# A two-layer graph network kernel: the second layer summed over node and relation before the relation product, with TensorE doing a step's relation products ahead of its sums

## Chip, cores and metric

The kernel runs on one core of a Trainium2 chip. The metric is the device time of one execution in microseconds (us). Lower is better. All data are float32 in HBM; the work is done by TensorE (PE, its weight loads shown as PEld), VectorE (DVE), ScalarE (ACT), GpSimd (POOL) and the DMA queues, which SyncE (SP) and GpSimd feed.

## The reference, cut to what matters

There are N = 12500 nodes of D = 256 features and E = 212500 edges, sorted by destination, each with one of R = 16 relation types and a weight.

```python
h = jnp.maximum(_layernorm(x), 0.0)
x = x + attention(h, Wq, bq, Wk, bk, Wv, bv, Wo, bo, src, dst)      # 8 heads, segment softmax over dst
h = jnp.maximum(_layernorm(x), 0.0)
all_msg  = einsum('nf,rfo->rno', h, weight)                          # 16 products of 256x256 for each node
msg      = all_msg[type, src] * edge_weight
gate     = sigmoid(einsum('nf,rf->rn', h, gate_weight))[type, src]
x = x + relu(segment_sum(msg * gate[:, None], dst))
```

The second layer can be written in two orders. The messages can be made for every node and relation and then summed over edges (the kernel before), or the scaled rows h[src] can be summed over the edges of each pair of destination node and relation, and the sum multiplied by that relation's matrix (the changed kernel). The result is the same up to rounding.

## The kernel before, in words

Four stages follow each other, each with a barrier behind it.

- `project`: layer norm, keys and values for 98 tiles of 128 nodes (`TILES` = 98), and lists of the edges turned so that 128 edges of a column lie on 128 partitions.
- `attend`: 119 blocks (`BLOCKS`) of up to 14 columns of 128 edges. GpSimd gathers `kv_rows[src]` (L842), VectorE makes the scores (L863, L877), TensorE expands the queries (L1033) and sums the weighted values by one-hot matrices (L1043).
- `messages`: for each of 98 node tiles the attention output, residual and layer norm, and then 16 relation products. An operand is split into a high and a low part of type float32r, and a product is high x high + high x low + low x high, for each half c of the 256 features (L1397, with 512 output columns). ScalarE (L1327) and VectorE (L1255) scale the products by the gate and SP stores 16 x 256 values for each node to `msg_rows`. The small work of the next tile lies among them (L1375 turns the attention rows, L1382 is the output product, L1389 turns the hidden rows).
- `collect`: 119 blocks. GpSimd gathers rows of `msg_rows` (L1500), one indirect DMA for each of 1661 columns of 128 edges; VectorE makes a one-hot with the edge weight (L1525); TensorE sums (L1562, float32, two passes shown for each product) and adds what the block before hands on (L1568); ScalarE takes the sums (L1550), VectorE adds the residual (L1518).

`attend_any` and `collect_any` are for edge lists that don't fit the fast path; with this input their bodies are skipped.

Within a stage every engine walks through its own program in order, and semaphores join them; what stands first in an engine's loop body must be released before anything behind it can start.

Of the kernel before, what the change touches and what calls it, by code (L numbers as in the profile page):

```python
# [53 lines left out]
QG = [4, 4, 4, 2]  # L54
assert LAST_B == 9
# [6 lines left out]
            "any_total_out", "any_grouped_c", "any_added", "any_q_taken", "any_q_out")  # L62

LIST_SEMS = ("src_in", "weight_in", "rows_in", "scratch_out", "scratch_in", "prev_in", "list_stores")
# [50 lines left out]
def build(nc, x, src, dst, etype, eweight, wq, bq, wk, bk, wv, bv, wo, bo, wrel, wgate, out):  # L115
# [9 lines left out]
    msg_rows = dram("msg_rows", [N * R, D], F32)  # L125
# [6 lines left out]
    with ExitStack() as whole:  # L132
        def keep(name, shape, dt):
# [4 lines left out]
        ident = keep("ident", [P, P], F32)  # L138
        iota_row = keep("iota_row", [P, P], F32)
        iota_col = keep("iota_col", [P, 1], F32)  # L140
        eps = keep("eps", [P, 1], F32)
        src_idx = keep("src_idx", [P, BLOCKS, B], I32)
        msg_idx = keep("msg_idx", [P, BLOCKS, B], I32)
        weight = keep("weight", [P, BLOCKS, B], F32)
        local = keep("local", [P, BLOCKS, B], F32)
        new_run = keep("new_run", [P, BLOCKS, B], F32)
        not_first = keep("not_first", [P, BLOCKS, B], F32)
        not_last = keep("not_last", [P, BLOCKS, B], F32)
        base = keep("base", [P, BLOCKS], I32)
        low_base = keep("low_base", [P, BLOCKS], I32)  # L150
        low_shift = keep("low_shift", [P, BLOCKS], F32)
        is_last = keep("is_last", [P, BLOCKS], F32)
        irregular = keep("irregular", [P, 1], I32)
        carry_row = keep("carry_row", [P, BLOCKS], F32)
        w_q = keep("w_q", [P, C, D], F32)
        b_q = keep("b_q", [1, D], F32)
        ones_row = keep("ones_row", [1, P], F32)

        w_o = keep("w_o", [P, C, D], F32)
        b_o = keep("b_o", [P, D], F32)  # L160
        gate_w = keep("gate_w", [P, C, R], F32)
        late_in = whole.enter_context(nc.semaphore("late_in"))

        project(nc, list_sems, x, src, dst, etype, eweight, wq, bq, wk, bk, wv, bv, hT_rows, kv_rows, run_flags, local_rows,
                end_rows, fault_rows, ident, iota_row, iota_col, eps, src_idx, msg_idx, weight, local, new_run, not_first, not_last, base,
                low_base, low_shift, is_last, carry_row, irregular, w_q, b_q, ones_row)
        attend(nc, hT_rows, kv_rows, run_flags, local_rows, agg_rows, ident, iota_row, iota_col, src_idx, local, new_run,
               not_first, not_last, base, is_last, carry_row, w_q, b_q, ones_row, wo, bo, wgate, w_o, b_o, gate_w, late_in)
        attend_any(nc, any_sems, hT_rows, q_rows, w_q, b_q, ones_row, kv_rows, agg_rows, max_rows, irregular, ident, iota_row, iota_col, src_idx, local, base)
        messages(nc, x, agg_rows, w_o, b_o, wrel, gate_w, x1_rows, msg_rows, ident, eps)  # L170
        collect(nc, msg_rows, x1_rows, iota_row, msg_idx, weight, local, base, low_base, low_shift, out)
        collect_any(nc, any_sems, msg_rows, x1_rows, acc_rows, irregular, ident, iota_row, iota_col, msg_idx, weight, local,
                    base, out)


def project(nc, sems, x, src, dst, etype, eweight, wq, bq, wk, bk, wv, bv, hT_rows, kv_rows, run_flags, local_rows, end_rows,
            fault_rows, ident, iota_row, iota_col, eps, src_idx, msg_idx, weight, local, new_run, not_first, not_last, base,
            low_base, low_shift, is_last, carry_row, irregular, w_q, b_q, ones_row):
    with ExitStack() as ctx:
# [6 lines left out]
        def sem(name):  # L186
            return ctx.enter_context(nc.semaphore(name))

# [22 lines left out]
        type_rows = sb("type_rows", [BLOCKS, P * B], I32)  # L211
        weight_rows = sb("weight_rows", [BLOCKS, P * B])
        place_rows = sb("place_rows", [BLOCKS, P * B])
        src_f_rows = sb("src_f_rows", [BLOCKS, P * B])
        msg_f_rows = sb("msg_f_rows", [BLOCKS, P * B])
# [10 lines left out]
        low_first = sb("low_first", [P, BLOCKS])  # L226
        tmp = sb("tmp", [P, BLOCKS])
        tmp2 = sb("tmp2", [P, BLOCKS])
# [14 lines left out]
        src_in, weight_in, rows_in = sems["src_in"], sems["weight_in"], sems["rows_in"]  # L243
# [19 lines left out]
        ROUNDS = 16  # L263
        DST_LOADS = 16 * (2 + B - LAST_B)
        PLACES, MESSAGES = 1, 3
# [3 lines left out]
        def turned_list(r):  # L269

            lists = (place_rows, weight_rows) if r % 2 == 0 else (src_f_rows, msg_f_rows)
            tiles = (local, weight) if r % 2 == 0 else (src_idx, msg_idx)
            which, part = r // 2 // 4, r // 2 % 4
# [826 lines left out]
def messages(nc, x, agg_rows, w_o, b_o, wrel, gate_w, x1_rows, msg_rows, ident, eps):  # L1100

    with ExitStack() as ctx:  # L1102
# [99 lines left out]
        def _(dve):  # L1202
# [56 lines left out]
            def body(j, u):  # L1259
# [3 lines left out]
                if more:  # L1263
                    attention(i1, j1, u1)
# [702 lines left out]
```

## Time and profile before

| | us |
|---|---|
| median of 3 runs | 5893.4 (5892.85 to 5895.22) |
| the profiled execution's own time | 5893.85 |
| its span, first to last instruction | 5892.3 |
| TensorE, busy | 4322.7 |
| VectorE, busy | 3270.3 |
| ScalarE, busy | 2229.5 |
| GpSimd, busy | 3165.6 |

Busy times are of the whole span. The stages have different limits, so they are read stage by stage. Of TensorE's matmuls the listed duration is from start to a modelled end and they overlap: the pace is the distance between starts. The granted clock is a share of 2.4 GHz.

### The profile page before, as it was taken

The numbers are of one execution on the slowest core, as the hardware profiler recorded it, in microseconds if no ns is written. First come the engines' busy times: TensorE is split into PE (matmuls) and PEld (weight loads), VectorE is DVE, ScalarE is ACT, GpSimd is POOL, SyncE is SP. The second block draws the span as 40 slices with busy tenths as digits, with TensorE's granted clock in tenths as the row PEclk, the third lists the DMA queues.
The fourth block names the chain that finished last, engine by engine and source line by source line (L and its number), as shares of the span: only waits on it lengthen the run. The fifth ranks groups of instructions, "written<-read, shape, count | busy, mean of one in ns | idle before, by whom it ended". The sixth has DMA issues, their size and how long they took to land. (4 is left out here: it accounts for less than half of the span.)

```text
span 5892.3 us, 61073 instructions
## 1 busy us (share of the span) xinstructions
PE 4322.7 (73%) x18586; PEld 3490.2 (59%) x18586; DVE 3270.3 (56%) x6711; ACT 2229.5 (38%) x4592; POOL 3165.6 (54%) x3351
## 2 busy tenths in 40 slices
PE   7788888888888888799999999755454554554545
PEld 5566666666666666578888888644343443443434
DVE  7788888888888888754555454422222222222222
ACT  5555555555555555455555555400000000000000
POOL 0367777777777777400000000177777777777776
PEclk9888888888888888899999999877777777777777
DMA  7777777777777777545545554444444444444443
GB/s 227 261 234 238 236 236 235 235 233 235 237 236 236 235 233 235 175 188 197 194 191 194 194 195 192 172 119 119 121 119 121 119 120 121 119 120 120 119 121 110
DMA packets 412237, 1081.36 MB, mean 184 GB/s; under 512 B 75045, under 2 KB 192862, under 8 KB 386820
## 3 DMA queue, kind: packets, MB, share of 16 engines
q0 software_dynamic: 213872, 657.55, 37.9%
q1 hardware_dynamic: 198036, 419.88, 19.6%
q8 instruction: 150, 2.46, 0.2%
q14 instruction: 179, 1.47, 0.1%
HBM read 788.01 MB, written 289.13 MB: 183 GB/s over the span
## 5 line engine op out<-in xcount | busy, mean ns | idle before, releaser
L1500 POOL DMA_INDIRECT msg_in<-msg_rows,msg_idx x1661 | 1579.3, 951 | 1840.4 <-POOLq L1102 1334.7
L842 POOL DMA_INDIRECT kvg<-kv_rows,src_idx x1661 | 1573.5, 947 | 760.2 <-issue 485.6
L1562 PE MATMUL sum_ps_c<-msg_in,hot 128*128 128x256 f32 x3322 | 1004.5, 475 | 1043.6 <-DMA msg_in<-msg_rows,msg_idx 1043.6
L1562 PEld LDWEIGHTS sum_ps_c<-msg_in,hot 128*128 128x128 f32 x3322 | 806.1, 247 | 1242.0 <-issue 1087.9
L1043 PE MATMUL sum_ps<-kvg,onehot 128*128 128x264 f32 x3322 | 1011.3, 475 | 194.5 <-DVE kvg L926 194.5
L1043 PEld LDWEIGHTS sum_ps<-kvg,onehot 128*128 128x128 f32 x3322 | 792.9, 243 | 387.9 <-issue 215.7
L1518 DVE SCALAR_TENSOR_TENSOR result<-sums_c,x_in 128x256 f32<-128x256 f32 x119 | 50.6, 425 | 1586.0 <-ACT sums_c L1550 1586.0
L1550 ACT COPY sums_c<-sum_ps_c 128x256 f32<-128x256 f32 x119 | 44.3, 372 | 2055.6 <-PE sum_ps_c L1568 2019.7
L1033 PE MATMUL qe_ps<-q_win,onehotT 128*128 128x256 f32 x3322 | 520.4, 297 | 246.5 <-DVE kvg L863 243.1
L1397 PE MATMUL big_ps<-w_hi,h_hi 128*128 128x512 f32 x1568 | 663.5, 423 | 0.0
L1397 PE MATMUL big_ps<-w_hi,h_lo 128*128 128x512 f32 x1568 | 620.9, 396 | 0.0
L1397 PE MATMUL big_ps<-w_lo,h_hi 128*128 128x512 f32 x1568 | 620.6, 396 | 0.0
L1033 PEld LDWEIGHTS qe_ps<-q_win,onehotT 128*128 128x128 f32 x3322 | 429.5, 191 | 312.3 <-issue 305.1
L1255 DVE TENSOR_SCALAR msg<-big_ps,gate 128x256 f32<-128x256 f32 x784 | 343.3, 479 | 380.4 <-PE big_ps L1397 380.4
L863 DVE TENSOR_TENSOR kvg<-kvg,qe_ps 128x1024 f32<-128x1024 f32 x475 | 499.0, 1071 | 12.5 <-DMA kvg<-kv_rows,src_idx 9.8
L987 ACT ACTIVATE onehot<-iota_row,local 128x128 f32<-128x128 f32 x1661 | 498.2, 388 | 0.0
L926 DVE TENSOR_TENSOR kvg<-kvg,small_ps 128x2048 f32<-128x2048 f32 x238 | 468.0, 2006 | 1.0 <-ACT small_ps L982 1.0
L877 DVE TENSOR_REDUCE score<-kvg 128x112 f32<-128x3584 f32 (+1 forms) x119 | 459.9, 3864 | 0.0
L1327 ACT ACTIVATE msg<-big_ps,gate 128x256 f32<-128x256 f32 x784 | 326.7, 467 | 302.5 <-PE big_ps L1397 299.8
L1525 DVE TENSOR_SCALAR hot<-iota_row,low_local,weight 128x128 f32<-128x128 f32 x1661 | 438.3, 359 | 0.0
L1397 PEld LDWEIGHTS big_ps<-w_hi,h_lo 128*128 128x128 f32 x1568 | 294.6, 188 | 71.6
L1397 PEld LDWEIGHTS big_ps<-w_hi,h_hi 128*128 128x128 f32 x1568 | 295.9, 189 | 56.5
(198 smaller groups left out, 4667.6 us busy)
## 6 DMA issues: line engine op xcount, KB each, us to landing
msg_rows<-msg SPq DMA_DIRECT2D x196, 1024.0 KB, 3.9
local_wide<-local_rows SPq DMA_DIRECT2D x119, 448.0 KB, 5.6
kvg<-kv_rows,src_idx POOLq DMA_INDIRECT x1661, 3.8
msg_in<-msg_rows,msg_idx POOLq DMA_INDIRECT x1661, 2.7
kv_rows<-kv_two SPq DMA_DIRECT2D x48, 512.0 KB, 3.1
agg_rows<-sums SPq DMA_DIRECT2D x119, 132.0 KB, 4.5
hT_win<-hT_rows SPq DMA_DIRECT2D x119, 128.0 KB, 5.2
x_in<-x_rows SPq DMA_DIRECT2D x119, 128.0 KB, 2.2
```

Source lines behind the costliest of these rows:

```text
L842: pool.indirect_dma_start(out=kv[u][:, t, 0:2 * D], out_offset=None, in_=kv_rows, in_offset=bass.IndirectOffsetOnAxis(ap=src_idx[:, i, t:t ...
L863: nc.vector.tensor_tensor(k, k, qe_ps[g % 2][:, 0:groups[g], :], ALU.mult).then_inc(prod_got, 1)
L877: nc.vector.tensor_reduce(score[:, :, 0:n], kv[u][:, 0:n, 0:D].rearrange("p t (h d) -> p h t d", h=H), AX.X, ALU.add).then_inc(fwd_got, 1)
L926: nc.vector.tensor_tensor(v, v, e, ALU.mult).then_inc(ev_got, 1)
L987: last = nc.scalar.activation(onehot[v][:, t, :], iota_row[:, :], ACT.Abs, bias=local[:, i, t:t + 1], scale=-1.0)
L1033: last = nc.tensor.matmul(qe_ps[g % 2][:, t, :], onehotT[v][:, sum(QG[:g]) + t, :], q_win[v][:, part * D:(part + 1) * D], start=part == 0, ...
L1043: last = nc.tensor.matmul(sum_ps[:, :], onehot[i % 2][:, t, :], kv[u][:, t, D:ROW], start=t == 0, stop=t == B - 1 and i == 0)
L1255: last = nc.vector.tensor_scalar(msg[:, u, rel, :], big_ps[g % 4][:, rel % 2, :], gate[:, u, rel:rel + 1], None, ALU.mult)
L1397: last = nc.tensor.matmul(out, h[:, u, c, :], w(c), start=n == 0, stop=n == 3 * C - 1)
L1500: pool.indirect_dma_start(out=msg[u][:, t, :], out_offset=None, in_=msg_rows, in_offset=bass.IndirectOffsetOnAxis(ap=msg_idx[:, i, t:t + 1 ...
L1525: last = nc.vector.tensor_scalar(hot[u][:, t, :], iota_row[:, :], local_flat[:, bass.ds(i * B + t, 1)], weight_flat[:, bass.ds(i * B + t, ...
L1562: last = nc.tensor.matmul(sum_ps[u][:, :], hot[u][:, t, :], msg[u][:, t, :], start=t == 0, stop=t == B - 1 and isinstance(i, int) and i == 0)
```

## The change

`project` no longer makes the lists for the second layer; `attend` no longer loads weights for it.

`messages` is replaced by `hidden`, for the same 98 tiles: attention output, residual (the sum with the bias now on GpSimd), layer norm, and the 16 gate logits, stored beside the hidden row in `h_rows` (256 + 16 values). No relation product and no `msg_rows`. Tiles are double-buffered. The relation weights are split into `w_hi` and `w_lo` on the way (four parts), and the edge lists are laid out again: in rows of 24 tiles of 128 edges, with a key (destination, relative to the first of the triple) x 16 + type.

`collect` is new. It walks through 554 triples of three tiles of 128 edges (`TRIPLES`), four triples to a group, 139 groups (`GROUPS`). For each triple, GpSimd gathers the three tiles of `h_rows[src]`; ScalarE scales them by gate x weight into high parts; VectorE makes three one-hot matrices over (node, relation) of 208, 272 and 304 columns (the first lies in a field of 480 columns with zeros) and the low parts; TensorE multiplies both parts with the one-hots (`build_sums`, 12 matmuls, 3680 columns together) into a sum for 30 nodes x 16 relations and each half of the features; ScalarE copies this out of PSUM as a high part with the relation turned outward, VectorE subtracts for the low part (960 columns each). When the four triples of a group are there, TensorE multiplies for each of 16 relations (`transform`: 96 matmuls of 256 columns, a quarter of them at each triple of the following group), and a small float32 product (`merge`) puts the rows in place and adds what the group before hands on.

The core of the diff, the loops of the new `collect`:

```diff
+            def prepare(q):                       # VectorE
+                u, g = q % 2, q // 4
+                wait(dve, s_put, q - 1)
+                for t in range(3):
+                    low, high = OFFSETS[t]
+                    nc.vector.tensor_scalar(hot[u][:, hot_at[t]:hot_at[t] + widths[t]], iota_wide[:, R * low:R * high],
+                                            column(key_list, 3 * q + t), None, ALU.is_equal)
+                dve.wait_ge(hi_got, q + 1)
+                for t in range(3):
+                    n = 3 * q + t - GT * g
+                    last = nc.vector.scalar_tensor_tensor(
+                        h_lo[u][:, t, :], h_in[:, q % HRING, t, 0:D], scale[g % 2][:, n:n + 1],
+                        h_hi[u][:, t, :].bitcast(F32), ALU.mult, ALU.subtract)
+                last.then_inc(lo_got, 1)
+            def low_sums(q):
+                u, v, w = q % 2, q // 4 % 2, q % 4
+                dve.wait_ge(s_hi_got, q + 1)
+                nc.vector.tensor_tensor(split(s_lo[v], w), built(s_ps[u]), split(s_hi[v], w).bitcast(F32), ALU.subtract
+                                        ).then_inc(s_lo_got, 1)
...
+            def body(g, w, q):                    # VectorE
+                if w == 3 and g + 1 < GROUPS:
+                    scales(g + 1)
+                if w == 0 and 0 <= g - 2 < GROUPS:
+                    places(g - 2)
+                if q + 1 < TRIPLES:
+                    prepare(q + 1)
+                if q < TRIPLES:
+                    low_sums(q)
+                if w == 2 and g + 1 < GROUPS:
+                    choose(g + 1)
+                if w == 3 and 0 <= g - 2 < GROUPS:
+                    finish(g - 2)
...
+            def high_sums(q):                     # ScalarE
+                u, v, w = q % 2, q // 4 % 2, q % 4
+                act.wait_ge(s_put, q + 1)
+                nc.scalar.copy(split(s_hi[v], w), built(s_ps[u])).then_inc(s_hi_got, 1)
...
+            def body(g, w, q):                    # ScalarE
+                if w == 0 and 0 <= g - 2 < GROUPS:
+                    take_product(g - 2)
+                if w == 3 and g + 1 < GROUPS:
+                    gates(g + 1)
+                if q + 1 < TRIPLES:
+                    high_parts(q + 1)
+                if q < TRIPLES:
+                    high_sums(q)
+                if w == 2 and 0 <= g - 2 < GROUPS:
+                    take_sums(g - 2)
...
+            def transform(g, w):                  # TensorE
+                v, rows = g % 2, rows_in(g)
+                if w == 0:
+                    pe.wait_ge(s_lo_got, min(4 * g + 4, TRIPLES))
+                    wait(pe, product_got, g - 1)
+                for rel in range(4 * w, 4 * w + 4):
+                    for c in range(C):
+                        for n, (s, weights) in enumerate(((s_hi, w_hi), (s_hi, w_lo), (s_lo, w_hi))):
+                            last = nc.tensor.matmul(o_ps[g % 2][0:rows, 0:D], s[v][:, c, rel, 0:rows], weights[:, c, rel, :],
...
+            def body(g, w, q):                    # TensorE
+                if 0 <= g - 1 < GROUPS:
+                    transform(g - 1, w)
+                if q < TRIPLES:
+                    build_sums(q)
+                if w == 1 and 0 <= g - 2 < GROUPS:
+                    merge(g - 2)
```

(The engine's name behind a `def` is set there for the reader.) `built` reads the sums from PSUM with a step of 16 values (64 bytes) along the nodes. `choose(g)` makes the gate logits of a group's 12 tiles: two products of 192 columns and a reduction; it waits for the rows of the group's four triples. `gates(g)` is the sigmoid, `scales(g)` multiplies by the edge weights, `high_parts(q)` needs them. GpSimd's gathers run up to 8 triples ahead (`HRING`), each waiting for `lo_got` of the triple whose buffer it takes. `build_sums(q)` waits for `lo_got` of q and for `s_lo_got` of q - 2.

In `hidden`, TensorE's body of a tile is

```diff
+            for k in range(TILES + 2):
+                if k < TILES:
+                    attention_turned(k)
+                if 0 <= k - 2 < TILES:
+                    hidden_turned(k - 2)
+                if k < TILES:
+                    output(k)
+                if 0 <= k - 2 < TILES:
+                    gates(k - 2)
```

and ScalarE's is `attention_turned(k)` (a copy out of PSUM), `normalise(k - 2)`, `deviation(k - 1)`, `gates(k - 3)`, `hidden_turned(k - 2)`.

## Rows read from the trace of the kernel before

**Rows 1.** Windows by stage: length, busy of PE, PEld, DVE, ACT, POOL; clock, DMA, GB/s

```profile
233.00:2495.00 2262.00, 1807.74 (x8308) 1460.32 (x8308) 1935.68 (x2385) 1287.76 (x2733) 1573.51 (x1661) 0.86 0.76 232
2500.00:3794.00 1294.00, 1275.59 (x5880) 1036.39 (x5880) 645.15 (x1967) 758.49 (x1474) 0.00 (x0) 0.99 0.50 193
3794.00:5892.00 2098.00, 1055.43 (x3558) 850.92 (x3558) 507.93 (x1899) 44.27 (x119) 1579.25 (x1661) 0.73 0.41 119
```

**Rows 2.** The page: the chain that ended last, shares of the span

```profile
POOL 27%; issue 9%; PE 0%; POOLq 0%; DMA 0%; DVE 0%; ACT 0%
```

**Rows 3.** The page's groups: busy us, mean ns | idle before, what ended it

```profile
L1500 POOL DMA_INDIRECT msg_in<-msg_rows,msg_idx x1661 | 1579.3, 951 | 1840.4 <-POOLq L1102 1334.7
L1562 PE MATMUL sum_ps_c<-msg_in,hot 128*128 128x256 f32 x3322 | 1004.5, 475 | 1043.6 <-DMA msg_in<-msg_rows,msg_idx 1043.6
```

**Rows 4.** Timeline of messages: start us, length us, engine, line, instructions

```profile
3000.09 0.40 PE L1397 MATMUL big_ps<-w_hi,h_hi 128*128 128x512 f32 x1
...
3001.77 0.84 ACT L1327 ACTIVATE msg<-big_ps,gate 128x256 f32<-128x256 f32 x2 [0.96 <-PE big_ps L1397]
...
3002.19 0.39 PE L1397 MATMUL big_ps<-w_hi,h_hi 128*128 128x512 f32 x1
...
3002.90 0.38 PE L1375 MATMUL attT_ps<-ident,att 128*128 128x128 f32 x2
...
3004.53 1.02 PE L1382 MATMUL o_ps<-w_o,attT 128*128 128x256 f32 x4
```

**Rows 5.** Timeline of attend, TensorE

```profile
1514.84 1.18 PE L1033 MATMUL qe_ps<-q_win,onehotT 128*128 128x256 f32 x8 [2.02 <-DVE kvg L863]
1517.63 9.06 PE L1043 MATMUL sum_ps<-kvg,onehot 128*128 128x264 f32 x28 [1.61 <-DVE kvg L926]
...
1527.11 1.20 PE L1033 MATMUL qe_ps<-q_win,onehotT 128*128 128x256 f32 x8
```

**Rows 6.** ScalarE's groups by form: busy us, mean ns

```profile
L1327 ACT ACTIVATE msg<-big_ps,gate 128x256 f32<-128x256 f32 x784 | 326.7, 467 | 302.5 <-PE big_ps L1397 299.8 <-DVE w_lo L1283 2.8
L1311 ACT ACTIVATE ht<-x,shift,rstd 128x256 f32<-128x256 f32 x98 | 58.9, 601 | 95.5 <-DVE shift L1235 95.5
L975 ACT CAST q_win<-q_ps 128x256 fp32r<-128x256 f32 x119 | 44.3, 372 | 275.0 <-PE q_ps L1071 275.0
L404 ACT COPY hT_two<-hT_ps 128x512 f32<-128x512 f32 x49 | 30.1, 613 | 2.7 <-DVE hp_lo L542 2.7
L1322 ACT ACTIVATE gate<-gate_sum 128x16 f32<-128x16 f32 x98 | 21.2, 217 | 1.1
L429 ACT CAST wp_hi<-w_all 128x256 fp32r<-128x256 f32 x2 | 1.3, 640 | 0.0
L430 ACT CAST wp_hi<-w_all 128x256 fp32r<-128x256 f32 x2 | 0.8, 400 | 0.0
```

**Rows 7.** VectorE's groups by form

```profile
L926 DVE TENSOR_TENSOR kvg<-kvg,small_ps 128x2048 f32<-128x2048 f32 x119 | 271.1, 2278 | 1.0 <-ACT small_ps L982 1.0
L1518 DVE SCALAR_TENSOR_TENSOR result<-sums_c,x_in 128x256 f32<-128x256 f32 x119 | 50.6, 425 | 1586.0 <-ACT sums_c L1550 1586.0
L1233 DVE RECIPROCAL rstd<-std 128x1 f32<-128x1 f32 x98 | 15.0, 153 | 1.7 <-ACT std L1308 1.7
```

**Rows 8.** Timeline of collect, VectorE, with GpSimd at work beside it

```profile
4508.51 3.67 DVE L1525 TENSOR_SCALAR hot<-iota_row,low_local,weight 128x128 f32<-128x128 f32 x14
```

**Rows 9.** Windows about two of attend's gaps (columns as in rows 1)

```profile
1512.00:1516.00 4.00, 1.98 (x14) 1.59 (x13) 3.72 (x8) 3.97 (x10) 2.83 (x3) 1.00 0.89 305
1516.00:1520.00 4.00, 2.39 (x7) 1.89 (x7) 4.00 (x5) 3.97 (x12) 3.05 (x4) 0.51 0.88 293
1520.00:1524.00 4.00, 4.00 (x13) 3.22 (x12) 3.90 (x2) 1.00 (x1) 3.09 (x4) 0.64 0.74 215
...
1536.00:1540.00 4.00, 3.04 (x7) 2.45 (x8) 4.00 (x5) 3.97 (x10) 3.09 (x4) 0.57 0.87 281
```

**Rows 10.** Timeline at the start of messages, TensorE at the lower clock

```profile
2504.47 2.08 PE L1382 MATMUL o_ps<-w_o,attT 128*128 128x256 f32 x4 [0.46 <-ACT attT L1304]
```

More of the change, by code:

```diff
@@ L172, in build @@
[L172 to L178, printed above, removed]
+        ident = keep("ident", [P, P])
@@ L1432, in _, with list_turned @@
-            attention_turned(0)
-            output(0)
-            hidden_turned(0)
-            pe.wait_ge(w_lo_got, 1)
-            gates(0, 0)
-            rounds(pe, body, TILES, 2)
-def collect(nc, msg_rows, x1_rows, iota_row, msg_idx, weight, local, base, low_base, low_shift, out):
+            def list_turned(r):
+                if r == 0:
+                    pe.wait_ge(keys_got, 1)
+                    pe.wait_ge(ends_got, 3)
+                elif r == 6:
+                    pe.wait_ge(src_f_got, 1)
+                elif r == 12:
+                    pe.wait_ge(lists_in, 128)
+                elif r == 18:
+                    pe.wait_ge(type_f_got, 1)
+                wait(pe, turn_got, r)
+                rows = turned_list(r)[0]
+                for t in range(4):
+                    last = nc.tensor.transpose(turn_ps[:, t, :], rows[:, t, :], ident[0:LIST_ROWS, 0:LIST_ROWS])
+                last.then_inc(turn_put, 1)
@@ L1441, in collect @@
+def collect(nc, h_rows, x1_rows, iota_wide, w_hi, w_lo, src_list, key_list, weight_list, type_list, place, low_shift,
+            low_base, out):
     with ExitStack() as ctx:
@@ L1493, in _ @@
+            load(0)
+            load(1)
+            for g in range(GROUPS):
+                store(g)
+                if g + 2 < GROUPS:
+                    load(g + 2)
+            for u in range(2):
+                sp.wait_ge(out_done[u], 16 * len(range(u, GROUPS, 2)))
         @block.gpsimd
         def _(pool):
-            def body(j, u):
-                i, _, _ = step(j, u)
-                wait(pool, sum_done, i - 2)
+            for q in range(TRIPLES):
+                wait(pool, lo_got, q - HRING + 1)
@@ new lines, in _ @@
+            gates(0)
+            high_parts(0)
+            def body(g, w, q):
[9 more added lines that the diff above has]
+                    take_sums(g - 2)
+            turn(body)
@@ L1572, in _, with build_sums @@
-            rounds(pe, body, BLOCKS, RING)
+            def build_sums(q):
+                u = q % 2
+                pe.wait_ge(lo_got, q + 1)
+                wait(pe, s_lo_got, q - 1)
+                for t in range(3):
+                    low, high = OFFSETS[t]
+                    for n, h in enumerate((h_hi, h_lo)):
+                        width = whole if t == 0 and n == 0 else widths[t]
+                        for c in range(C):
+                            last = nc.tensor.matmul(s_ps[u][:, c, R * low:R * low + width], h[u][:, t, c * P:(c + 1) * P],
+                                                    hot[u][:, hot_at[t]:hot_at[t] + width],
+                                                    start=t == 0 and n == 0, stop=t == 2 and n == 1)
+                last.then_inc(s_put, 1)
```

1221 lines of the change are left out of this document (738 added, 483 removed).

## Prediction, on record before the changed kernel was timed

> **What bounds the kernel now.** I read the windows by stage first, because the whole-span shares mix stages with different limits. The first two stages end at about 2495 us [rows 1]; `messages` takes 2500 to 3794 and `collect` 3794 to the end. In `messages` TensorE is busy for 1275.6 of 1294 us at a clock of 0.99: it is the bound. In `collect` it is busy for half of the stage at a clock of 0.73, and only GpSimd is at work all along. The chain of waits says the same: 27% of the span is GpSimd's gathers and 9% their issue [rows 2], together the 2.1 ms of `collect`. The page's groups give the pace: 1661 gathers of 951 ns with 506 us of idle time in the stage (1840.4 less the 1334.7 before it), so 1.26 us from one to the next, and TensorE waited 1043.6 us for them [rows 3]. So the second layer costs 5892 - 2495 = 3397 us now: 1.3 ms of TensorE, then 2.1 ms of GpSimd. The change is worth what it makes of these 3397 us; the 2495 before them stay (fewer lists in `project`, some 5 us, against barriers that clear semaphores).
>
> **What the change adds: TensorE's work in the new `collect`.** I need the pace of float32r matmuls at full clock. With 512 columns, nine distances between starts fill 3000.09 to 3002.19 us: 233 ns each [rows 4]. With 256 columns, eight of them take 1.20 us with the last one's modelled 283 ns: 0.917 over 7, 131 ns each [rows 5]; each has its own weight load, as each new product will. The line through both is 27 ns + 0.40 ns a column.
> - `transform`: 96 x 131 ns = 12.6 us for a group.
> - `build_sums`: 12 matmuls, two of 480, two of 208, four of 272, four of 304 columns: 0.44 + 0.22 + 0.55 + 0.60 = 1.81 us for a triple, 7.2 us for a group.
> - `merge`: two float32 products of 256 columns, of two passes each. Four passes take 1.02 us, 0.384 of it the tail of the last [rows 4]: 0.21 us a pass, 0.85 us for a group.
>
> That makes 20.7 us for a group, 2870 us for 139. GpSimd's 12 gathers in it take 15.1 us at the pace of [rows 3], so gathers no longer bind, and run ahead by up to eight triples.
>
> **What stands on the path between.** TensorE's body puts `transform` ahead of `build_sums`. At w = 1, 2, 3 that is harmless: the sums of the group before are there. At w = 0, `transform(g - 1, 0)` needs the low parts of the last triple of g - 1, whose sums TensorE finished just before. Behind this wait stand the whole quarter of products and `build_sums(4g)`, whose inputs are ready; nothing else of TensorE's can fill the hole. How long is it? Durations:
> - ScalarE's copy of the sums, 960 values out of PSUM: 256 take 372, 512 take 613 ns [rows 6], so 0.94 ns each more: 1.03 us.
> - VectorE's subtraction of 960: 2048 take 2278, 256 take 425 ns [rows 7], 1.03 ns each: 1.15 us.
> - `high_parts`, three of 256 from SBUF with a scale from SBUF: a plain cast from SBUF is 400 ns, the scale adds 467 - 372 = 95 [rows 6]; two in a row overlap (0.84 us for two of 467 ns [rows 4]): 1.35 us for three.
> - `prepare`: one-hots of 784 columns. Fourteen of 128 columns take 3.67 us beside a working GpSimd [rows 8], 0.26 each; with one element a cycle more (0.96 GHz as in the slope above) 0.34 + 0.41 + 0.45 = 1.2 us. The least is 0.26 x 3 = 0.8. Low parts 3 x 0.42 = 1.25 us.
> - `choose`: two of 192 values (0.36 each by the slope), a reduction of 192 (as much), three handovers: 1.2 us. `gates` 0.22 [rows 6], `scales` 0.16 [rows 7], 0.05 us for each handover between engines.
>
> At every group's end the hole is longer than the copy and the subtraction, because the next group's gates are made there, ahead of them in both queues. From the end of `build_sums(4g + 2)` as zero: ScalarE copy 1.1, VectorE subtraction 2.3, `choose(g + 1)` 3.5, `gates` 3.8, `scales` 4.0, `high_parts(4g + 4)` on ScalarE to 5.35, low parts on VectorE to 6.6. TensorE finished `build_sums(4g + 3)` at 3.15 + 1.8 = 4.95. Its copy stands behind `high_parts` on ScalarE: 5.4 to 6.4; its subtraction stands behind the low parts on VectorE: 6.65 to 7.8. TensorE goes on at 7.85: idle for 2.9 us. If the gates were early, it would be 0.05 + 1.03 + 0.05 + 1.15 + 0.05 = 2.3 us. In the other three steps VectorE needs 1.2 + 1.25 + 1.15 = 3.6 and ScalarE 2.4 us, under the 4.95 of TensorE, so they hide. One-hots need not be known well: in the long chain they run beside `high_parts`.
>
> Group: 20.7 + 2.9 = 23.6 us; 139 of them 3275 us. The start (12 gathers of 1.26 us, landing, gates, and four steps without products, which VectorE paces) and the end (product copy, merge, sums, store) add 40.
>
> **The clock.** In `attend` the granted clock is 0.86 [rows 1]. TensorE idles there for 2.0 and 1.6 us with eight matmuls between [rows 5], and behind them runs at half speed: 0.51 and 0.64 in two windows of 4 us, 0.57 in one of the next block [rows 9], that is about 5 and 2.5 us of busy time at 1.2 instead of 2.4 GHz, 2 us lost a block on average. A hole of 2.9 us behind a full 20 us is somewhat less idle in all than those 3.6. Nothing: 0; as in `attend`: 2.2 us a group. I take the middle, 1.1 us, 153 us in all, and keep 0 and 306 for the range.
>
> **The cost of `hidden`, which takes the place of `messages`.** No relation products; per tile TensorE has two turns (0.38 us each), the output product (1.02), gates (four short passes, some 0.5) [rows 4]: 2.3 us warm, nearly double cold (2.08 for the output product [rows 10]). But ScalarE and TensorE hand over in a ring: turn 0.38, copy 0.42, `normalise` behind the copy 0.65 (601 ns [rows 6]), turn of the hidden row 0.45, output 1.02, gates 0.5, next turn: 3.4 us warm, 5.5 cold. VectorE (eight operations, 2.1 us with those of 256 at 425 ns and the small ones at 150 to 200 [rows 7], 2.5 with handovers) is below. GpSimd's sum of 256 is in no row: at VectorE's 0.43 or at four times that it fits below 3.4, and goes for nothing; at more than 3.4 us it would be the pace. I take 4.0 x 98 = 392, plus splitting weights, laying the lists and starting up, 48: 440 us. Bounds 3.3 x 98 + 20 = 340 and 5.2 x 98 + 50 = 560.
>
> **Sum.** 2495 + 440 + 3275 + 40 + 153 = 6403 us of span, 1.6 more as the profiled execution's own time, which lies within 0.5 us of the runs' median. I say 6400: 8.6% slower. The trade looks good by the count of products, but it turns a gather-bound 2.1 ms plus 1.3 ms of matmuls into 2.87 ms of matmuls with a hole in each group, and the `hidden` chain comes on top.
>
> **Rivals.**
> 1. Strided reads cost more. `built` steps by 64 bytes in PSUM. For: a cast of 256 values in steps of 32 bytes from SBUF took 640 against 400 ns [rows 6], 0.94 ns a value more. Against: VectorE's product of 2048, whose second operand steps by 56 bytes in PSUM, keeps 1.03 ns a value with no surcharge [rows 7]. With the surcharge on ScalarE's 960 the copy costs 1.93 us; it stands once ahead of `choose` and ScalarE's queue absorbs part, so the hole grows by 0.9 us: 125 us, 6530. With as much on VectorE too, whose subtraction is in the chain twice, it grows by 2.7 us in all: 375 us, 6780. Chance 0.13. The Trainium skill (SBUF — State Buffer, section "Door 1: The DMA port swizzle") says that SBUF lines hold 16 bytes and PSUM's 8, and that stepping past a line pays. The SBUF casts here agree (640 against 400 ns); the PSUM operand on VectorE does not.
> 2. No hole (the other side). If `transform(g - 1, 0)` found its input ready, through a much shorter path than I count, TensorE would run through: 2495 + 440 + 2870 + 40 = 5845 us, 0.8% faster. The point from which it decides: a hole under (5893 - 5845) / 139 = 0.35 us, or under 1.1 us if `hidden` costs its lowest 340. Against: copy and subtraction alone are 2.2 us in series. Chance 0.05, with 0.01 more for a draw.
> 3. The clock falls for most of the stage. If TensorE got 0.73 as in `collect` before [rows 1], the cold share would be 54%: 20.7 us of work would take 20.7 / 0.73 = 28.4, 139 x 7.7 = 1070 more, near 7300. Against: there it idles for half of the time, here for an eighth. Chance 0.03.
>
> The forecast keeps 0.78. Slower 0.94, same 0.01, faster 0.05; 0.2% is what a measurement of this kernel can tell. Range: low 2495 + 380 + 2870 + 40 + 320 (hole of 2.3) = 6105, or 6065 at the lowest `hidden`; high 2495 + 560 + 3315 + 306 = 6676. I give 6080 to 6680, which leaves out the faster case and the far ends of rivals 1 and 3.
>
> **What the profile will show.** Right, if in `collect` TensorE has 139 idle times of nearly 3 us in front of the first relation product, released by VectorE's low sums, TensorE is busy for about seven eighths, GpSimd's gathers pause, and the period is 23 to 25 us. The clock over the stage tells its term: 1.0 for nothing, about 0.86 for as in `attend`. `hidden` should show a tile each 3.4 to 4.5 us. Wrong, if holes end at once, if matmuls of 256 columns are not 131 ns apart, if steps w = 1 to 3 also wait (then VectorE or ScalarE is the pace), or if gathers are waited for.

## The result and the profile after

The changed kernel takes 6247.7 us (10 runs, 6209.4 to 6274.6) against 5893.1 us (10 runs, 5887.2 to 5896.9) for the kernel before: ratio 1.0602, 95% interval [1.0577, 1.0627]. Forecast were 6400 us and slower with 0.94, range 6080 to 6680. The direction, the mechanism and the range held; the time was forecast 152 us too long. The profiled execution took 6234.2 us with a span of 6232.6.

I read the changed kernel in the order in which I read the one before. First the windows by stage (columns as in [rows 1]), for `project`, `attend`, `hidden` and the new `collect`:

```profile
0.00:218.00 218.00, 178.32 (x812) 135.36 (x812) 173.20 (x448) 135.94 (x261) 11.40 (x25) 0.97 0.80 252
218.00:2480.00 2262.00, 1809.13 (x8308) 1460.69 (x8308) 1936.19 (x2385) 1288.34 (x2733) 1580.69 (x1661) 0.86 0.76 232
2494.00:2885.00 391.00, 269.37 (x1273) 214.37 (x1273) 227.45 (x840) 177.09 (x515) 75.15 (x106) 0.73 0.51 153
2885.00:6232.00 3347.00, 2913.44 (x20546) 2827.43 (x20546) 2035.94 (x4869) 1305.55 (x2634) 1598.87 (x1661) 0.93 0.29 81
```

`attend` is the same 2262 us long, and ends 14 us earlier because `project`, which makes fewer lists, is shorter. From there the second layer takes 404 + 3347 = 3751 us where it took 3397. In `collect` TensorE is busy for 87% of the stage at a clock of 0.93, and GpSimd, which was at work throughout, for 48%. So the bound went from the gathers to TensorE.

The page's chain of waits now runs over TensorE, with VectorE and ScalarE in it, and no longer over the gathers of [rows 2]:

```profile
PE 37%; DVE 8%; ACT 6%; issue 3%; POOL 0%; DVEq 0%; DMA 0%; ACTq 0%; POOLq 0%
```

What VectorE and ScalarE do there is in the page's groups (busy us, mean ns | idle before, what ended it). The idle time is that of the engine:

```profile
L1668 POOL DMA_INDIRECT h_in<-h_rows,src_list x1661 | 1598.9, 963 | 1678.0 <-DVE hc_lo L1715 1270.3
...
L1835 PE MATMUL product_ps<-w_hi,s_hi 128*128 128x256 f32 x4448 | 1380.9, 310 | 400.1 <-DVE s_lo L1723 400.1
L1723 DVE TENSOR_TENSOR s_lo<-s_ps,s_hi 128x960 fp32r<-128x960 f32 x554 | 640.5, 1156 | 1141.2 <-ACT s_hi L1780 1141.2
...
L1780 ACT CAST s_hi<-s_ps 128x960 fp32r<-128x960 f32 x554 | 531.7, 960 | 1687.3 <-PE s_ps L1822 1687.2
```

TensorE waits 400.1 us in front of the first relation product, for VectorE's low sums; the waits add up over 138 times, 2.9 us each. The gathers wait for a free buffer (`hc_lo`). [rows 3] was the other way round: there TensorE waited for the gathers.

One such wait in the timeline (start us, length us). The rows shown are the chain from the gate logits to the first product, over three engines:

```profile
4518.38 0.35 DVE L1698 TENSOR_REDUCE logit<-picked 128x12 f32<-128x192 f32 x1
...
4518.77 0.21 ACT L1765 ACTIVATE gate<-logit 128x12 f32<-128x12 f32 x1 [2.00 <-DVE logit L1698]
...
4519.01 0.17 DVE L1702 TENSOR_TENSOR scale<-gate,weight_list 128x12 f32<-128x12 f32 x1 [0.28 <-ACT gate L1765]
4519.10 0.88 DVE L1710 TENSOR_SCALAR hot<-iota_wide,key_list 128x208 fp32r<-128x208 f32 x3
...
4519.22 1.31 ACT L1773 ACTIVATE hc_hi<-h_in,scale 128x256 fp32r<-128x256 f32 x3 [0.24 <-DVE scale L1702]
...
4519.64 0.44 PE L1822 MATMUL s_ps<-hot,hc_lo 128*128 128x304 f32 x2
4520.44 0.94 ACT L1780 CAST s_hi<-s_ps 128x960 fp32r<-128x960 f32 x1
4520.57 1.28 DVE L1715 SCALAR_TENSOR_TENSOR hc_lo<-h_in,scale,hc_hi 128x256 fp32r<-128x256 f32 x3 [0.58 <-ACT hc_hi L1773]
...
4521.76 1.15 DVE L1723 TENSOR_TENSOR s_lo<-s_ps,s_hi 128x960 fp32r<-128x960 f32 x1
...
4522.97 0.39 PE L1835 MATMUL product_ps<-w_hi,s_hi 128*128 128x256 f32 x1 [2.89 <-DVE s_lo L1723]
```

TensorE ends its sums at 4520.08. Their high part could be taken at once, but ScalarE is at the next triple's high parts until about 4520.5, because the gates came only at 4518.98; VectorE then has the low parts ahead of the subtraction. This is the order of operations that the prediction wrote out.

What the idle time does to the clock stands in windows of 1 us over the same place (columns as in [rows 1]):

```profile
4519.00:4520.00 1.00, 1.00 (x9) 0.83 (x7) 0.97 (x4) 0.78 (x2) 0.00 (x0) 1.00 0.42 122
4520.00:4521.00 1.00, 0.08 (x1) 0.00 (x0) 0.43 (x2) 1.00 (x3) 0.00 (x0) 1.00 0.05 17
4521.00:4522.00 1.00, 0.00 (x0) 0.00 (x0) 1.00 (x4) 1.00 (x4) 0.00 (x0) 1.00 0.00 0
4522.00:4523.00 1.00, 0.03 (x1) 0.04 (x1) 1.00 (x2) 0.85 (x3) 0.40 (x1) 1.00 0.00 0
4523.00:4524.00 1.00, 1.00 (x6) 1.00 (x7) 1.00 (x5) 0.00 (x0) 0.70 (x2) 0.73 0.06 16
4524.00:4525.00 1.00, 1.00 (x7) 1.00 (x6) 1.00 (x4) 0.00 (x0) 0.80 (x1) 0.50 0.52 141
4525.00:4526.00 1.00, 1.00 (x7) 1.00 (x7) 0.66 (x2) 0.00 (x0) 0.90 (x1) 0.50 0.67 194
4526.00:4527.00 1.00, 1.00 (x7) 1.00 (x7) 0.00 (x0) 0.00 (x0) 0.67 (x2) 0.57 0.54 145
4527.00:4528.00 1.00, 1.00 (x10) 0.95 (x9) 0.00 (x0) 0.00 (x0) 0.69 (x2) 1.00 0.18 70
```

The clock is full until TensorE starts again, and about 0.5 us later it falls to its lower level (0.50, 1.2 of 2.4 GHz) for some 3.3 us. That this happens in every group follows from the stage's mean: 3.3 of 23.9 us at half speed give 0.93, which is what the stage shows. So each idle time is paid twice: 2.9 us, and about half of 3.3 us.

### The profile page after: what moved, and what is told of

Read it like the earlier page. It is cut to its first block, busy times and chain, and to the rows that moved or that the text cites. A ratio compares the mean times of both kernels' runs of the same rounds, so it can differ in the third digit from the quotient of the medians.

```text
span 6232.6 us, 91213 instructions
## 1 busy us (share of the span) xinstructions
PE 5170.3 (83%) x30939; PEld 4637.8 (74%) x30939; DVE 4381.5 (70%) x8544; ACT 2906.9 (47%) x6143; POOL 3266.1 (52%) x3453
## 3 DMA queue, kind: packets, MB, share of 16 engines
q1 hardware_dynamic: 190502, 233.30, 11.5%
## 4 chain that ended last, share of the span: by engine, by line
PE 37%; DVE 8%; ACT 6%; issue 3%; POOL 0%; DVEq 0%; DMA 0%; ACTq 0%; POOLq 0%
PE product_ps L1835 23%; PE s_ps L1822 12%; ACT hc_hi L1773 3%; DVE s_lo L1723 3%; ACT s_hi L1780 2%; DVE hc_lo L1715 2%; PE sum_ps_c L1846 1%; PE sum_ps_c L1850 1%; DVE picked L1694 1%; DVE logit L1698 1%; DVE chosen L1690 1%; ACT gate L1765 0%; DVE scale L1702 0%; POOL h_in L1668 0%; DVEq L1688 0%
## 5 line engine op out<-in xcount | busy, mean ns | idle before, releaser
L1668 POOL DMA_INDIRECT h_in<-h_rows,src_list x1661 | 1598.9, 963 | 1678.0 <-DVE hc_lo L1715 1270.3
L1835 PE MATMUL product_ps<-w_hi,s_hi 128*128 128x256 f32 x4448 | 1380.9, 310 | 400.1 <-DVE s_lo L1723 400.1
L1723 DVE TENSOR_TENSOR s_lo<-s_ps,s_hi 128x960 fp32r<-128x960 f32 x554 | 640.5, 1156 | 1141.2 <-ACT s_hi L1780 1141.2
L1835 PE MATMUL product_ps<-w_hi,s_lo 128*128 128x256 f32 x4448 | 1345.4, 302 | 0.0
L1835 PE MATMUL product_ps<-w_lo,s_hi 128*128 128x256 f32 x4448 | 1336.6, 300 | 0.0
L1835 PEld LDWEIGHTS product_ps<-w_hi,s_hi 128*128 128x128 f32 x4448 | 921.3, 207 | 437.5 <-DVE s_lo L1723 433.9
L1835 PEld LDWEIGHTS product_ps<-w_lo,s_hi 128*128 128x128 f32 x4448 | 932.3, 210 | 3.6
L1835 PEld LDWEIGHTS product_ps<-w_hi,s_lo 128*128 128x128 f32 x4448 | 924.9, 208 | 0.0
L1822 PE MATMUL s_ps<-hot,hc_hi 128*128 128x480 f32 (+2 forms) x3324 | 836.4, 333 | 27.6 <-DVE hc_lo L1715 27.6
L1715 DVE SCALAR_TENSOR_TENSOR hc_lo<-h_in,scale,hc_hi 128x256 fp32r<-128x256 f32 x1662 | 702.9, 476 | 80.2 <-ACT hc_hi L1773 80.2
L1773 ACT ACTIVATE hc_hi<-h_in,scale 128x256 fp32r<-128x256 f32 x1662 | 724.5, 502 | 33.3 <-DVE scale L1702 33.3
```

What stands on the lines that cost most here:

```text
L1668: pool.indirect_dma_start(out=h_in[:, q % HRING, t % 3, :], out_offset=None, in_=h_rows, in_offset=bass.IndirectOffsetOnAxis(ap=column(src ...
L1715: last = nc.vector.scalar_tensor_tensor(h_lo[u][:, t, :], h_in[:, q % HRING, t, 0:D], scale[g % 2][:, n:n + 1], h_hi[u][:, t, :].bitcast(F ...
L1723: nc.vector.tensor_tensor(split(s_lo[v], w), built(s_ps[u]), split(s_hi[v], w).bitcast(F32), ALU.subtract).then_inc(s_lo_got, 1)
L1773: last = nc.scalar.activation(h_hi[u][:, t, :], h_in[:, q % HRING, t, 0:D], ACT.Copy, scale=scale[g % 2][:, n:n + 1])
L1822: last = nc.tensor.matmul(s_ps[u][:, c, R * low:R * low + width], h[u][:, t, c * P:(c + 1) * P], hot[u][:, hot_at[t]:hot_at[t] + width], s ...
L1835: last = nc.tensor.matmul(o_ps[g % 2][0:rows, 0:D], s[v][:, c, rel, 0:rows], weights[:, c, rel, :], start=rel == 0 and c == 0 and n == 0, ...
```

## The experiments

All are timed beside the kernel before, on the same chip in each set. e1 to e4, e5 to e7, and e8 with e9 are the three sets (before: 5895.7, 5895.3 and 5896.2 us).

| kernel | us, median (lowest to highest) | ratio to before, 95% interval | `hidden`, profiled us | `collect`, profiled us |
|---|---|---|---|---|
| changed kernel | 6247.7 (6209.4 to 6274.6) | 1.0602 [1.0577, 1.0627] | 404 | 3347 |
| e1 sums first | 5641.1 (5628.4 to 5650.8) | 0.9565 [0.955, 0.958] | 440 | 2713 |
| e2 gates early | 6105.6 (6090.6 to 6118.1) | 1.0353 [1.0336, 1.0371] | 444 | 3192 |
| e3 both | 5616.1 (5602.9 to 5634.1) | 0.9526 [0.9507, 0.9545] | 426 | 2714 |
| e4 kept busy | 6058.5 (6018.1 to 6099.8) | 1.0275 [1.0226, 1.0323] | 472 | 3146 |
| e5 hidden reordered | 5531.8 (5524.3 to 5536.3) | 0.9382 [0.9367, 0.9396] | 335 | 2713 |
| e6 hidden kept busy | 5548.0 (5546.6 to 5550.6) | 0.9412 [0.9397, 0.9426] | 351 | 2713 |
| e7 all three orders | 5528.7 (5520.6 to 5529.8) | 0.9372 [0.9359, 0.9385] | 335 | 2712 |
| e8 gap filled | 5518.9 (5514.8 to 5523.2) | 0.9359 [0.9347, 0.9372] | 326 | 2714 |
| e9 two products | 5009.1 (4996.1 to 5043.7) | 0.8489 [0.8471, 0.8506] | 333 | 2228 |

(`collect` is counted from its first gather to the end of the span; `hidden` from 2481, the end of `attend` in the changed kernel, to that gather, so it holds the barriers on both sides.)

### e1, the sums first

```diff
 # TensorE, body(g, w, q)
+                if q < TRIPLES:
+                    build_sums(q)
                 if 0 <= g - 1 < GROUPS:
                     transform(g - 1, w)
-                if q < TRIPLES:
-                    build_sums(q)
```

> Only TensorE's body is reordered: build_sums(q) ahead of transform(g - 1, w). Theory (a hole of 2.88 us at each group's end, because the first quarter of the products waits for the last low sums, and half clock behind it for 3.3 us, which costs 1.65): the 1.72 us of build_sums go into the hole, 1.16 us are left; period 23.87 - 1.72 = 22.15 us, 5995 us in all if the clock still falls, 20.5 us and 5766 us if it does not. Rival A (the 2.87 ms of matmuls are the whole story and the order costs nothing): unchanged, 6234 us. Rival B (with the products later VectorE or ScalarE become the pace): holes move to the other steps, 6100 to 6234 us.

Measured: 5641 us, 4.4% faster than the kernel before. The wait for the low sums is gone; windows of `hidden` and `collect`:

```profile
2494.00:2920.00 426.00, 302.13 (x1273) 239.63 (x1273) 229.10 (x840) 176.97 (x515) 74.99 (x106) 0.65 0.48 140
2920.00:5633.00 2713.00, 2674.89 (x20546) 2625.03 (x20546) 2010.63 (x4869) 1321.43 (x2634) 1658.72 (x1661) 0.99 0.36 100
```

TensorE is busy for 98.6% of the stage at 0.99, and the page's first group of products has no idle time before it:

```profile
L1835 PE MATMUL product_ps<-w_hi,s_hi 128*128 128x256 f32 x4448 | 1258.2, 283 | 0.0
```

The same 20546 matmuls and weight loads, in another order, are 634 us shorter. That is more than I expected (5766 us at full clock), for a reason in my arithmetic: between the last sums of a group and its first product now lie a quarter of products of the group before (2.9 us) and the next triple's sums (1.7 us), together more than the 2.9 us of the chain, so the whole wait is covered and the clock stays up. I had counted the next sums alone. e1 shows that the wait came from the order in TensorE's queue and not from data that nothing could cover.

### e2, the gates early, and e3, both

```diff
 # VectorE, body(g, w, q)
-                if w == 2 and g + 1 < GROUPS:
+                if w == 1 and g + 1 < GROUPS:
                     choose(g + 1)
 # ScalarE, body(g, w, q)
-                if w == 3 and g + 1 < GROUPS:
-                    gates(g + 1)
                 ...
                 if q < TRIPLES:
                     high_sums(q)
+                if w == 2 and g + 1 < GROUPS:
+                    gates(g + 1)
```

> Only the gates of the next group are moved one step earlier: choose(g + 1) at w = 1, the sigmoid behind the copy at w = 2; TensorE's order as in the changed kernel. Theory: the detour over gates, high parts and low parts leaves the path, and the hole shrinks from 2.88 to copy + subtraction + handovers, 0.05 + 0.97 + 0.05 + 1.15 + 0.05 = 2.3 us: 139 x 0.6 = 83 us less, 6150 us, and down to 5920 us if 2.3 us of idle time leave the clock alone. Rival (the gates are not on the path, copy and subtraction are all of it): hole 2.88 us, 6234 us.

> Both edits together. Theory: hole 2.25 - 1.72 = 0.5 us, no half clock: 18.4 us of float32r matmuls + 0.95 for merge + 0.5 = 19.85 us a group, 6234 - 139 x 4.02 = 5675 us, faster than the kernel before (5893) by 3.7%. Rival A: 6234 us. Rival B (VectorE, about 15 us a group, or ScalarE as the pace): above 5850 us.

Measured for e2: the page's group of the first product shows

```profile
L1835 PE MATMUL product_ps<-w_hi,s_hi 128*128 128x256 f32 x4448 | 1352.4, 304 | 309.4 <-DVE s_lo L1723 309.4
```

309.4 / 138 = 2.24 us a group, against 2.9. The prediction had 2.3 for copy, subtraction and handovers in a row. The 0.66 us less in 138 waits are 91 us of the 155 that the stage fell by. The rest lies in TensorE's busy time, which fell from 2913 to 2845 us for the same 20546 matmuls, at a mean clock of 0.95 in place of 0.93. In e3 the wait is zero as in e1, where 0.5 us of it was expected to stay (so 5616 us and not 5675), and `collect` takes 2714 us as in e1: the early gates are worth 155 us where TensorE waits for the chain, and nothing where it does not. Of the 25 us between e1 and e3 as timed, none comes from `collect` (2713 and 2714); their profiled executions differ by 14 us, all in `hidden`, whose code is the same.

### e4, TensorE kept busy in its wait

```diff
 # TensorE, transform(g, w)
                 if w == 0:
-                    pe.wait_ge(s_lo_got, min(4 * g + 4, TRIPLES))
                     wait(pe, product_got, g - 1)
+                    for n in range(20):
+                        nc.tensor.matmul(o_ps[g % 2][:, D:2 * D], w_hi[:, 0, n % R, 0:P], w_hi[:, 1, n % R, :],
+                                         start=True, stop=True)
+                    pe.wait_ge(s_lo_got, min(4 * g + 4, TRIPLES))
```

Twenty products that nobody reads, in place of idling; the wait itself stays as long as it is.

> The changed kernel with 20 extra float32r matmuls of 256 columns (0.12 us each) in front of the wait at w = 0, written to PSUM columns nobody reads: TensorE is busy in the hole for 2.4 of 2.88 us and waits as before. This measures the clock alone. Theory (idle time in the hole makes the clock fall, 1.65 us a group): granted clock 1.0 in collect, 6234 - 229 = 6005 us. Rival (the clock falls for another reason): clock 0.93 as before, and the extra work partly sticks out at half clock, 6234 to 6500 us.

Measured: 6058.5 us in spite of 2780 more matmuls. About one group from the profile, then `hidden` and `collect`:

```profile
4500.00:4523.00 23.00, 22.52 (x173) 21.89 (x173) 14.81 (x35) 9.87 (x20) 11.54 (x13) 1.00 0.31 86
2494.00:2952.00 458.00, 336.67 (x1273) 266.72 (x1273) 230.32 (x840) 176.86 (x515) 75.02 (x106) 0.56 0.45 131
2952.00:6098.00 3146.00, 3043.07 (x23326) 2964.89 (x23326) 2034.36 (x4869) 1306.78 (x2634) 1596.24 (x1661) 0.99 0.31 86
```

The clock stays at 1.00 and a group takes 22.4 us (from one `merge` to the next, 4499.97 to 4522.35) where it took 23.9. `collect` is 201 us shorter, 1.45 us a group, and as the data's wait was left in place, this is the clock's term by itself. The median fell by only 189 us, and the profiled execution by 134, since `hidden` took 68 us more there at a clock of 0.56. That pointed to the next question: why does the same `hidden` take from 404 to 472 us?

### e5, `hidden` in another order

```diff
 # VectorE, hidden, tile k
-    attention(k); affine(k - 2); residual(k - 1)
+    affine(k - 2); attention(k); residual(k - 1)
 # ScalarE, hidden, tile k
-    attention_turned(k); normalise(k - 2); deviation(k - 1); gates(k - 3); hidden_turned(k - 2)
+    normalise(k - 2); attention_turned(k); gates(k - 3); hidden_turned(k - 2); deviation(k - 1)
```

(Written in one line each here; on top of e1.) The reason is in the timeline of the changed kernel, one tile at full clock, TensorE and ScalarE:

```profile
2641.34 0.39 PE L1502 MATMUL attT_ps<-ident,att 128*128 128x128 f32 x2
...
2641.76 0.37 ACT L1443 COPY attT<-attT_ps 128x256 f32<-128x256 f32 x1 [1.36 <-PE attT_ps L1502]
...
2642.03 0.60 ACT L1454 ACTIVATE hx<-x,shift,rstd 128x256 f32<-128x256 f32 x1
...
2642.69 0.44 PE L1519 MATMUL hidT_ps<-ident,hx 128*128 128x128 f32 x2 [0.96 <-ACT hx L1454]
...
2642.96 1.03 PE L1511 MATMUL o_ps<-w_o,attT 128*128 128x256 f32 x4
...
2643.83 0.51 PE L1526 MATMUL gate_ps<-gate_w,hT 128*128 128x16 f32 x4
```

TensorE turns the attention rows, waits 0.96 us for ScalarE's copy and `normalise`, and only then turns the hidden rows: the ring that the prediction named. Output to output it is 3.13 us here, but in this stretch TensorE also turns edge lists in each tile (L1543, 0.45 us, not shown). Tiles with nothing else in them take 2.88 us at full clock and 4.53 us at the lower one; tiles with a list take 3.13 us or more, and 5.00 us.

> The kernel with the sums first (e1), and the hidden stage's queues put in another order: VectorE does affine(k-2), attention(k), residual(k-1); ScalarE does normalise(k-2), the copies of attention's turn(k), gates(k-3), the copies of the hidden turn(k-2), deviation(k-1). Theory A, that the tile of the hidden stage is paced by the ring turn, copy, normalise, turn across TensorE and ScalarE (warm tile 3.3 us, output to output, against about 2.8 us of the busiest engine's own work): 98 tiles x 2.8 + 48 = about 320 us in the stage, and with the collect stage at 2713 and the projection at 2480 the kernel takes about 5520 us. Theory B, that its pace is the granted clock of TensorE or an engine that is full: the stage stays at 404 to 470 us and the kernel at about 5640 us.

Measured: 5531.8 us, 109 less than e1, with `collect` at the same 2713. The tile is 2.61 us at full clock and 3.71 at the lower one, and the wait ahead of the hidden turn is gone; what is left is 0.24 us for the copy of the attention turn:

```profile
2639.54 1.13 PE L1511 MATMUL o_ps<-w_o,attT 128*128 128x256 f32 x4 [0.24 <-ACT attT L1443]
...
2642.15 1.13 PE L1511 MATMUL o_ps<-w_o,attT 128*128 128x256 f32 x4 [0.24 <-ACT attT L1443]
```

The ring was therefore on the path, as theory A has it. But the 109 us are not the ring's alone. Like with like, the new order takes 0.27 us off a tile at full clock (2.88 to 2.61), which is 26 us in 98 tiles, and 0.82 us at the lower one; the stage's clock also rose, from 0.65 in e1 to 0.84. Theory B has a share in the gain, and e6 shows how large it can be.

### e6, TensorE kept busy in `hidden`

```diff
 # TensorE, hidden_turned(k), on top of e1
-                pe.wait_ge(h_got, k + 1)
                 wait(pe, hT_got, k - 1)
+                for n in range(3):
+                    nc.tensor.matmul(hT_ps[k % 2][:, 0, :], ident[:, :], ident[:, :], start=True, stop=True)
+                pe.wait_ge(h_got, k + 1)
```

> The kernel with the sums first (e1), and in each tile of the hidden stage three float32 matmuls of 128 columns whose result nobody reads, in TensorE's wait ahead of the hidden turn. Theory A, that the differences between executions of one kernel come from the clock that TensorE is granted in the hidden stage, and that its wait of 0.96 us a tile is what lets it fall: the granted clock in the stage goes from about 0.64 to near 1.00, the tile takes 3.3 to 3.4 us, the stage about 370 us in place of about 440, the kernel about 5570 us, and its executions lie closer together than the 22 us of e1. Theory B, that the clock follows something else there: the clock stays where it was, the added matmuls take 0.44 us each at half clock and stick out of the wait, and the kernel takes 5640 to 5700 us.

Measured: 5548.0 us, 93 less than e1, and its four executions lie within 4 us of each other (e1: 22 us, the ten of the changed kernel: 65 us). Windows of 8 us at the same places of e1 and of e6 (TensorE's busy time, clock, DMA share, GB/s), first e1:

```profile
2580.00:2588.00 8.00, 6.08 (x22) 0.50 0.44 135
...
2740.00:2748.00 8.00, 6.08 (x20) 0.50 0.37 109
```

and e6:

```profile
2580.00:2588.00 8.00, 7.42 (x55) 1.00 0.72 219
...
2740.00:2748.00 8.00, 7.13 (x53) 1.00 0.66 197
```

At the end of its stage e1 runs the same tiles at full clock:

```profile
2904.00:2912.00 8.00, 5.12 (x35) 1.00 0.30 102
```

So in e1 the same code runs for long stretches at 0.50 and for others at 1.00; at the lower clock 20 to 22 matmuls fill 8 us, at the full one 35. In e6 both stretches are at 1.00, and over the stage the clock is 0.95 against e1's 0.65; `hidden` is 89 us shorter (351 us, where I expected 370) and `collect` the same. A tile takes 2.88 us at full clock in both, so the 0.83 us of unused matmuls cost nothing, and the 89 us are the clock's. The old order with its wait filled thus gets 93 us of the 109 of e5. The spread between executions, which the kernel before did not have (10 us over ten runs), goes down with it, from 22 to 4 us in four executions each. That the spread of the changed kernel comes from `hidden`'s clock alone was not tried on it directly.

### e7, the three orders together

This is e5 with the early gates of e2.

> Sums first, gates early in the collect stage, and the hidden stage's queues in the new order. If the hidden stage's order is worth what theory A of e5 says and the collect stage is bound by TensorE's own work (2713 us in e1 and in e3 alike), the gates are worth nothing on top: about 5520 us, the same as e5 within 10 us. If the gates still count, 5 to 20 us below e5.

Measured: 5528.7 us, 3 us from e5, with `collect` at 2712. As in e3, the gates are worth nothing once TensorE does not wait.

### e8, the last gap of `hidden` filled

```diff
 # TensorE, output(k), on top of e7
-                pe.wait_ge(attT_got, k + 1)
                 wait(pe, x1_got, k - 1)
+                nc.tensor.matmul(o_ps[k % 2][:, 0:P], ident[:, :], ident[:, :], start=True, stop=True)
+                pe.wait_ge(attT_got, k + 1)
```

> The kernel with all three changes of order (e7, 5529 us), and one float32 matmul of 128 columns whose result nobody reads in TensorE's remaining wait of 0.24 us in each tile of the hidden stage. Theory A, that what is left of the stage above 98 x 2.61 + 48 = 304 us is the time in which the granted clock is at half (0.84 over the stage in e5 and e7): the clock goes to 0.92 or more as in e6, the stage from 322 us to 305 to 312, the kernel to about 5515. Theory B: the added matmul takes 0.28 us, sticks out of a wait of 0.24 us, and the clock's share is paid back: 5525 to 5545.

Measured: 5518.9 us, 10 less than e7, with the clock in `hidden` at 0.91 against 0.84. The first gather comes at 2807.5 in place of 2815.7. The sign is as theory A has it; the ranges of the two overlap a little (up to 5523.2, from 5520.6), and they were timed in different sets, so the gain is likely and its size not settled. `hidden` took 313 us from 2494 on, against 322 in e7 and 305 to 312 expected. It is the fastest version with all products: 6.4% below the kernel before.

### e9, two products in place of three

```diff
 # TensorE, transform(g, w), on top of e7
-                        for n, (s, weights) in enumerate(((s_hi, w_hi), (s_hi, w_lo), (s_lo, w_hi))):
+                        for n, (s, weights) in enumerate(((s_hi, w_hi), (s_lo, w_hi))):
```

It leaves out the product with the low part of the relation weights, so its time is not that of a full replacement.

> The kernel with all three changes of order (e7), without the products of the high sums with the low part of the weights: 64 matmuls a group in place of 96. Theory A, that the collect stage is bound by TensorE's own work at 119 ns for a matmul of 256 columns: 32 x 119 ns = 3.8 us a group less, 139 times, so 529 us less: the stage 2185 us, the kernel about 5000 us. Theory B, that another engine or the chain over the engines is nearly as long (VectorE is busy for 2029 us of 2712 in the stage, 14.6 us a group, and the chain for a group's sums is 2.9 us beside that): the stage falls only to 2300 to 2450 us, the kernel to 5120 to 5270.

Measured: 5009.1 us, 519.6 less than e7. Over 139 x 32 = 4448 matmuls that is 117 ns each, so nearly all of what TensorE no longer does is saved, as theory A has it. But the next bound is near, and the four executions lie 48 us apart (4996.1 to 5043.7), though in the profiled one `hidden` took 333 us, as in e7 (335); what makes this spread was not tried. In the profiled execution (5043.7 us, the longest of the four) `collect` takes 2228 us where theory A has 2185, and the chain is the gathers':

```profile
POOL 26%; issue 16%; PE 2%; DMA 0%; DVE 0%; POOLq 0%; ACT 0%; DVEq 0%
```

There TensorE takes 15.4 us from one `merge` to the next (4486.41 to 4532.74, 46.3 us for three groups), and 1661 gathers stretch from 2814 to 4991, 1.31 us each, 15.7 us a group.

## Why the prediction was right, and where it was off

**The bound and the mechanism: right.** "At w = 0, `transform(g - 1, 0)` needs the low parts of the last triple of g - 1 [...] nothing else of TensorE's can fill the hole." The profile after shows the wait 138 times (forecast 139), 2.9 us each as forecast; the timeline shows the chain in the forecast order; e2 shortens it to 2.24 us (forecast 2.3); e1 removes it by the order alone. The durations behind it, forecast and measured: copy 1.03 and 0.96, subtraction 1.15 and 1.16, three high parts 1.35 and 1.31, three low parts 1.25 and 1.28, three one-hots 1.2 and 0.88 us.

**The mis-sized term: "96 x 131 ns = 12.6 us for a group".** In the changed kernel the products start 119 ns apart at full clock; those of one triple, with the last handover, take from 4505.28 to 4508.15, which is 2.87 us for 24, 11.5 us for a group. The rows between which they run:

```profile
4505.00 0.44 PE L1822 MATMUL s_ps<-hot,hc_lo 128*128 128x304 f32 x2
...
4508.15 0.60 PE L1822 MATMUL s_ps<-hot,hc_hi 128*128 128x480 f32 x2
```

I had divided the length of the eight matmuls of [rows 5] by seven distances, as if all were alike. Looked at again, with the window cut off behind the second of the eight, the trace of the kernel before gives

```profile
1527.11 0.48 PE L1033 MATMUL qe_ps<-q_win,onehotT 128*128 128x256 f32 x2
```

0.48 us less the last one's 283 ns: the second started 0.20 us after the first, and the six distances behind it are (0.917 - 0.20) / 6, 119 ns. The first product behind `merge` shows the same with 0.30 us (4500.65 to 4500.95 in e4). The same line carried the error into `build_sums` (forecast 1.81, measured 4503.56 to 4505.28, 1.72 us). Together 1.45 us a group, 200 us in all.

**The clock: right in kind, too small.** Forecast 1.1 us a group, "somewhat less idle in all than those 3.6". Measured: 1.65 us in the profile (3.3 us at half), 1.45 to 1.5 by e4. It paid back some 75 us of the error above. One idle time of 2.9 us behind 20 busy ones costs nearly what `attend` was priced at for two (2 us a block). The prediction's "2.2 us a group" for "as in `attend`" is not worked out there, while its rows give 2 us; with 2 us the forecast would be 14 us lower and the range's upper end 28.

**The sum.** A group took 18.4 (sums and products) + 0.95 (merge, with the pass behind it) + 2.88 (wait) + 1.65 (clock) = 23.9 us, as the period in the timeline (waits begin at 4520.08 and 4543.95). Forecast were 7.2 + 12.6, 0.85, 2.9 and 1.1: 24.7. `collect` came out at 3347 in place of 3468 us, `hidden` at 404 in place of 440, `project` 14 shorter: 6403 - 121 - 36 - 14 = 6232, the span of the profiled execution.

**`hidden`: right within its bounds.** The ring is the one forecast, 2.88 us at full clock, or 3.13 with a list to turn (forecast 3.4), and 4.53 at the lower clock (forecast 5.5). GpSimd's sum of 256, in no row of the kernel before, took 0.72 us and stood in nobody's way. e5 shows that the ring was on the path, and e6 that most of what the stage could still give was TensorE's clock: the changed kernel ran it at 0.73, which the prediction's 4.0 us a tile had covered without saying in what share.

**The rivals.** Rival 1 (strided reads): refuted by the page after. ScalarE's 960 values out of PSUM in steps of 64 bytes took 960 ns, less than the 1.03 us without a surcharge, and VectorE's 1156 ns are what its slope gave. The Trainium skill (SBUF — State Buffer, section "Door 1: The DMA port swizzle") gives PSUM lines of 8 bytes and says that a non-contiguous PSUM access slows matmuls. For these two reads, by ScalarE and VectorE, no surcharge is to be seen; the rule for matmuls is not tested by any run here. Rival 2 (no hole): refuted for this kernel, but e1 is what it described. Its 5845 us carried the same 131 ns; e1 took 5641, of which 139 x 1.45 = 200 us are that error. Rival 3 (the clock down for most of the stage): refuted, 0.93 over the stage.

So the change of algorithm was good and its schedule was not: of the 607 us between the changed kernel and e1, 138 x 2.9 = 400 are the wait, and some 139 x 1.65 = 229 the clock behind it; in the profiled executions `hidden` was 36 us longer in e1, the other way.

## What to carry to other kernels

When a loop's body on one engine holds work that waits for a result just made and work that is ready, the ready work goes first: one swap of two calls took 4.4% below the kernel before what had been 6.0% above it. A wait on TensorE costs more than its length where the clock falls behind it; filling it with products that nobody reads shows how much of the loss is the clock, and can pay by itself. Take the pace of a short instruction from starts inside a long run of it, not from the length of a group divided by its distances.

## What the runs showed of the hardware

- One idle time of 2.9 us in every 24 us put TensorE's clock at 0.50 for about 3.3 us, from some 0.5 us behind its restart on, with 20 busy us between. With waits of 2.24 us (e2) the mean clock of the stage was still 0.95, and with unused matmuls in the wait (e4) it was 0.99.
- In `hidden` the same code ran for long stretches at 0.50 and for others at 1.00, in different shares in each execution (0.73 over the stage in the changed kernel, 0.65 in e1, 0.56 in e4). TensorE waits 0.96 us a tile there; 0.83 us of unused matmuls in each of these waits brought the stage to 0.95 (e6).
- float32r matmuls with a weight load each start 119 ns apart for 256 columns at full clock; 213 ns at the lower one.
- A one-hot comparison on VectorE from float32 to float32r made 784 columns in three instructions in 0.88 us; its three low parts, 768 columns with two tensors read, took 1.28 us.
